# Weight and bias of the last norm as columns on the turned tiles, in a Mamba-and-MoE layer

## The chip, the cores and the metric

The kernel runs on one core of a Trainium2 chip. The metric is the device time of one execution in microseconds, the median of several runs. A profile is taken of one further execution, and its times are read against that execution's own time.

## The reference, cut to what matters

```python
xn = _layernorm(x)                                   # x: 4 batches of 1024 tokens, 128 wide
out = x + mamba(xn) + ffn(xn)                        # two branches on the same rows

def ffn(x):
    x = x + msa(layernorm(x) * ln1_w + ln1_b)        # 16 heads, scores over 1024 tokens
    h = layernorm(x) * ln2_w + ln2_b                 # the last norm, the one that is changed
    logits = h @ gate_w + gate_b                     # 8 experts
    one_hot = one_hot(argmax(logits))
    y = gelu(h @ w1[e]) @ w2[e]                      # for the expert e of each token, 512 wide
    return x + y
```

`ln2_w` and `ln2_b` have 128 numbers, one for each of the model's 128 columns. Two products use `h`: the one with `gate_w` and the one with `w1`. Everything is float32.

## The kernel before

The kernel is one program of six stages, one behind the other: projections, the shifts of the softmax, the main loop (attention scores and the scan side by side), the merge, the routing, and the experts. Within a stage each engine has its own list of instructions in program order, and semaphores join them. The order is written out by hand; there is no planner. The change lies in the merge and in the experts.

The merge takes the 32 tiles of 128 tokens in 4 batches of two chunks, a chunk being four tiles (512 rows). TensorE's list for a chunk is: the scan's output product for a batch (L1119, on its first chunk), the spread of the inverse softmax sums for the next chunk (L1139), and the attention's output product (L1128). Two batches behind, after the odd chunk, come the turns of the normed rows (L1149) and the gate products (L1156). VectorE divides the attention's rows by the spread sums (L1216), adds the residuals (L1224 into `x1`, L1227 into `total`), and then takes the second norm of the batch before (`second_norm`) and the moments of this one (L194, L197, L200). `RowNorm.rows` (L210, L213) writes the normed rows of a batch into `xn`; two more instructions over the batch's 128x1024 numbers multiply by `ln_w` and add `ln_b`, both held as 128 copies of a row, and write `hidden`. ScalarE takes the square root of the variances (L205) and copies the turned chunks from PSUM to `hT` (L1187), GpSimd adds `x1` to `total` (L1202). The last instruction of the merge adds `gate_b` to the gates (L1256).

Routing counts the tokens of each expert and gives each a slot. In the experts GpSimd scatters the rows of `hidden` to their slots in DRAM, in two shares of 16 tiles, and later gathers the results. 48 tiles of slots are loaded back; for each, TensorE turns the rows (L1434), VectorE copies the turned tile from PSUM to `rowsT` (L1493) and the expert's `w1` to a tile (L1491), TensorE makes the up product (L1441), ScalarE the gelu (L1479), TensorE the down product of the tile before (L1450), and VectorE copies that out (L1499).

The weights of the merge are loaded once, in the main loop, by SP's queue (`MergeLoads.load_weights`, L165 to L172); TensorE and VectorE wait for them in the merge.

Of the kernel before, what the change touches and what calls it, by code (L numbers as in the profile page):

```python
# [14 lines left out]
ALU = mybir.AluOpType  # L15
ACT = mybir.ActivationFunctionType
AX = mybir.AxisListType

P = 128
BATCH, SEQ, D = 4, 1024, 128  # L20
TOK = BATCH * SEQ
TILES = TOK // P
TPB = SEQ // P
# [25 lines left out]
EXPERTS, HID = 8, 512  # L49
# [100 lines left out]
class MergeLoads:  # L150


    def __init__(self, nc, ctx):
        sem = allocators(nc, ctx, "merge")[2]

        def sb(name, shape):
            return ctx.enter_context(nc.sbuf_tensor(f"merge_{name}", shape, F32, side="right"))

        self.w_proj = sb("w_proj", [P, D])
        self.w_out = sb("w_out", [P, SUBS, D])  # L160
        self.ln_w, self.ln_b = sb("ln_w", [P, D]), sb("ln_b", [P, D])
        self.gate_w, self.gate_b = sb("gate_w", [P, EXPERTS]), sb("gate_b", [P, EXPERTS])
        self.weights = sem("weights")

    def load_weights(self, eng, io):  # L165
        many = [(self.w_out[c * SUB_CH:(c + 1) * SUB_CH], io["L0_attn_W_out"].rearrange("(q p) d -> p q d", p=SUB_CH)) for c in range(N_HALF)]
        many += [(self.w_proj[:], io["L0_ffn_w_proj"]), (self.gate_w[:], io["L0_ffn_gate_w"])]
        many += [(t[:], io[n].rearrange("(o d) -> o d", o=1).to_broadcast([P, w])) for t, n, w in (
            (self.ln_w, "L0_ffn_ln2_w", D), (self.ln_b, "L0_ffn_ln2_b", D), (self.gate_b, "L0_ffn_gate_b", EXPERTS))]
        for dst, src in many:  # L170
            eng.dma_start(dst, src).then_inc(self.weights, 16)
        assert len(many) == MERGE_LOADS  # L172
# [889 lines left out]
def merge(nc, io, scratch, early, ident, y_gated, total, hidden, logits, w1, w2, expert_weights):  # L1062
# [3 lines left out]
    with ExitStack() as ctx:  # L1066
        sb, ps, sem = allocators(nc, ctx, "merge")
        w_proj, w_out = early.w_proj, early.w_out
        ln_w, ln_b, gate_w, gate_b = early.ln_w, early.ln_b, early.gate_w, early.gate_b
        weights = early.weights  # L1070
        xn = sb("xn", [P, TILES, D])
        x1 = sb("x1", [P, TILES, D])
# [5 lines left out]
        hT = [sb(f"hT{i}", [P, HALF]) for i in range(2)]  # L1078
        turn = [ps(f"turn{i}", [P, HALF]) for i in range(2)]
# [5 lines left out]
        x_rows = io["L0_attn_x"].rearrange("b (t p) d -> p (b t) d", p=P)  # L1085
        spread_ready, inverted, inverse_spread, yT_ready, attn_done, scan_done = (sem(n) for n in ("spread_ready", "inverted", "inverse_spread", "yT_ready", "attn_done", "scan_done"))
        x1_ready, scan_added = sem("x1_ready"), sem("scan_added")
        scaled, hidden_ready, h_turned, hT_ready, gated = (
            sem(n) for n in ("scaled", "hidden_ready", "h_turned", "hT_ready", "gated"))
        norm = RowNorm(sb, sem, "moe")  # L1090
        TPC = HALF // P
        CPB = TPB // TPC
# [17 lines left out]
        @block.tensor  # L1110
        def _(pe):
            def scan_products(b):
                if b:
                    pe.wait_ge(scan_added, b * CPB)
                for t in range(TPC):
                    for q in range(SUBS):
                        for c in range(CPB):
                            own = slice(c * SUB_CH, (c + 1) * SUB_CH)
                            mm = pe.matmul(scan[c][:, t * P:(t + 1) * P], y_gated[own, SUBS * b + q, t * P:(t + 1) * P],  # L1119
                                           w_out[own, q, :], start=q == 0, stop=q == SUBS - 1)  # L1120
                            if (t, q) == (TPC - 1, SUBS - 1):
                                mm.then_inc(scan_done, 1)

            def attn_product(c):
                pe.wait_ge(yT_ready, c + 1)
                for t in range(TPC):
                    b, tile = (c * TPC + t) // TPB, (c * TPC + t) % TPB
                    mm = pe.matmul(attn[c % 2][:, t * P:(t + 1) * P], yT[:, b, tile * P:(tile + 1) * P], w_proj[:], start=True, stop=True)  # L1128
                mm.then_inc(attn_done, 1)

            def spread_inverses(c):

                if c % CPB == 0:
                    pe.wait_ge(inverted, c // CPB + 1)
                if c >= 1:
                    pe.wait_ge(yT_ready, c)
                for t in range(TPC):
                    b, span = (c * TPC + t) // SPANS, (c * TPC + t) % SPANS
                    mm = pe.matmul(spread_inverse[:, t * P:(t + 1) * P], spread[:, span].rearrange("p h d -> p (h d)"),  # L1139
                                   inverse[:, b, :], start=True, stop=True)  # L1140
                mm.then_inc(inverse_spread, 1)

            def turn_hidden(c):
                if c % CPB == 0:
                    pe.wait_ge(hidden_ready, c // CPB + 1)
                if c >= 2:
                    pe.wait_ge(hT_ready, c - 1)
                for t in range(TPC):
                    mm = pe.transpose(turn[c % 2][:, t * P:(t + 1) * P], hidden[:, c * TPC + t, :], ident[:])  # L1149
                mm.then_inc(h_turned, 1)  # L1150

            def gates(c):
                pe.wait_ge(hT_ready, c + 1)
                for t in range(TPC):
                    at = (c * TPC + t) * EXPERTS
                    mm = pe.matmul(gate[:, at:at + EXPERTS], hT[c % 2][:, t * P:(t + 1) * P], gate_w[:], start=True, stop=True)  # L1156
                mm.then_inc(gated, 1)

            pe.wait_ge(spread_ready, 1)
            spread_inverses(0)  # L1160
            pe.wait_ge(weights, 16 * MERGE_LOADS)
            for c in range(CHUNKS + 2 * CPB):
                if c < CHUNKS:
                    if c % CPB == 0:
                        scan_products(c // CPB)
                    if c + 1 < CHUNKS:
                        spread_inverses(c + 1)
                    attn_product(c)

                if c % CPB == CPB - 1 and c >= 2 * CPB:  # L1170
                    own = range(c + 1 - 3 * CPB, c + 1 - 2 * CPB)
                    for k in own:
                        turn_hidden(k)
                    for k in own:
                        gates(k)

        @block.scalar
        def _(act):
            for b in range(BATCH):
                t = slice(b * TPB, (b + 1) * TPB)  # L1180
                act.dma_start(total[:, t, :], x_rows[:, t, :]).then_inc(x_loaded[b], 16)

            def copies(c):
                act.wait_ge(h_turned, c + 1)
                if c >= 2:
                    act.wait_ge(gated, c - 1)
                act.activation(hT[c % 2][:], turn[c % 2][:], ACT.Copy).then_inc(hT_ready, 1)  # L1187

            for b in range(BATCH):
                norm.root(act, b)  # L1190
                if b >= 1:
                    for c in range((b - 1) * CPB, b * CPB):
                        copies(c)
            for c in range((BATCH - 1) * CPB, CHUNKS):
                copies(c)
# [8 lines left out]
        @block.vector  # L1204
        def _(dve):
            rows = lambda t: t.rearrange("p (t d) -> p t d", t=TPC)
            wide = [P, TPB, D]

            def invert(b):
                dve.wait_ge(y_loaded[b], 32)  # L1210
# [16 lines left out]
                dve.tensor_tensor(total[:, tiles, :], rows(scan[c % 2][:]), total[:, tiles, :], ALU.add).then_inc(scan_added, 1)  # L1227

            def second_norm(b):
                tiles = slice(b * TPB, (b + 1) * TPB)  # L1230
                norm.rows(dve, xn, x1, b)
                dve.wait_ge(norm.rows_done, (b + 1) * TPB)
                dve.tensor_tensor(xn[:, tiles, :], xn[:, tiles, :], ln_w[:].unsqueeze(1).to_broadcast(wide), ALU.mult).then_inc(scaled, 1)
                dve.wait_ge(scaled, b + 1)
                dve.tensor_tensor(hidden[:, tiles, :], xn[:, tiles, :], ln_b[:].unsqueeze(1).to_broadcast(wide),
                                  ALU.add).then_inc(hidden_ready, 1)

            spans = ident[:].rearrange("p (h s) -> p s h", s=SPANS)
            dve.tensor_copy(spread[:], spans.unsqueeze(3).to_broadcast([P, SPANS, HEADS, DK])).then_inc(spread_ready, 1)
# [20 lines left out]
MERGE_LOADS = 7  # L1260
# [98 lines left out]
            dve.tensor_copy(tile_expert[:], clipped[:])  # L1359


def experts(nc, scratch, ident, hidden, slot, tile_expert, w1, w2, weights, total, result):

# [1 line left out]
    with ExitStack() as ctx:  # L1367
        sb, ps, sem = allocators(nc, ctx, "moe")
# [4 lines left out]
        BUF = 2  # L1373
# [113 lines left out]
        def _(dve):  # L1487
            def copy_rows(i, j):
                e = expert_of(dve, i, j)
                dve.wait_ge(up_done, i * TURN + j + 1)  # L1490
                dve.tensor_copy(w1_tile[j % BUF][:], w1[:, bass.ds(e * HID, HID)]).then_inc(w1_ready, 1)  # L1491
                dve.wait_ge(turned, i * TURN + j + 1 + TURN)
                dve.tensor_copy(rowsT[j % BUF][:], turn[j % BUF][:, 0:P]).then_inc(rowsT_ready, 1)  # L1493

            def copy_out(i, j):
                if j % LOAD == 0:
# [38 lines left out]
def layer(nc, io, out):  # L1535
    scratch = Scratch(nc)
    with ExitStack() as ctx:
# [25 lines left out]
        with tail:  # L1563
# [18 lines left out]
                expert_weights = tail.enter_context(nc.semaphore("expert_weights"))  # L1582
                merge(nc, io, scratch, early, ident, y_gated, total, hidden, logits, w1, w2, expert_weights)
            route(nc, logits, slot, tile_expert)
            experts(nc, scratch, ident, hidden, slot, tile_expert, w1, w2, expert_weights, total, out)


# [22 lines left out]
```

## Time and profile before

| | us |
|---|---|
| median of 3 runs (lowest to highest) | 1379.94 (1379.74 to 1379.99) |
| the profiled execution | 1379.5 |
| its span | 1377.8 |
| busy: TensorE / VectorE / ScalarE / GpSimd | 1158.5 / 1166.0 / 1048.3 / 114.7 |

The merge lies between 1133 and 1212 us of the span, the routing between 1212 and 1225, and the experts behind them. Times in rows are microseconds from the span's start unless they are marked ns. A row of the timeline gives start, duration, engine, line, operation, what is written from what is read, and in square brackets the idle time before it with what ended it. Consecutive instructions of one kind are one row with their count; a product in float32 appears as two matmul records. PEclk is the granted clock of TensorE: 1.00 is 2.4 GHz and 0.50 is 1.2 GHz.

### The profile page before, as it was taken

What the parts mean: (1) busy time and instruction counts of PE and PEld (TensorE: products, weight loads), DVE (VectorE), ACT (ScalarE), POOL (GpSimd) and SP (SyncE); (2) the same over time, 40 slices, a digit from 0 to 9 for tenths busy, and PEclk for the clock granted to TensorE, in tenths of its full rate; (3) what the DMA queues carried; (4) which work ended last, traced back from release to release, by engine and by line L of the source; (5) the groups of instructions that cost most, each with busy time, mean ns of one, the idle gap of its engine ahead of it and who ended that gap; (6) DMA issues with size and microseconds to landing.
All of it is one profiled execution on the core that took longest, in us unless ns stands there. A gap on an engine that the chain in (4) does not pass through costs nothing. (4 is left out here: it accounts for less than half of the span.)

```text
span 1377.8 us, 19808 instructions
## 1 busy us (share of the span) xinstructions
PE 1158.5 (84%) x6200; PEld 380.4 (28%) x6201; DVE 1166.0 (85%) x2119; ACT 1048.3 (76%) x1357; POOL 114.7 (8%) x117
## 2 busy tenths in 40 slices
PE   5577588999999969999999999999999976726991
PEld 2233111222222211111111111111111116616991
DVE  7988488999999989999999999999999975933441
ACT  5668488999999979999999999999999970101320
POOL 0011410000000000000000000000000001135034
PEclk9789555555555579999999999999999998757995
DMA  5488792211121046777867577776667509003223
GB/s 171 135 269 268 279 224 54 46 26 45 47 46 32 16 125 153 171 162 174 206 159 182 133 170 184 177 183 146 155 152 173 118 21 301 3 19 96 67 86 99
DMA packets 91867, 181.60 MB, mean 132 GB/s; under 512 B 17952, under 2 KB 50272, under 8 KB 88416
## 3 DMA queue, kind: packets, MB, share of 16 engines
q1 hardware_dynamic: 85568, 174.17, 49.4%
q0 software_dynamic: 2048, 4.20, 1.0%
q10 hardware_dynamic: 4160, 2.10, 0.6%
q8 instruction: 47, 0.77, 0.3%
q14 instruction: 44, 0.36, 0.1%
HBM read 136.91 MB, written 43.52 MB: 131 GB/s over the span
## 5 line engine op out<-in xcount | busy, mean ns | idle before, releaser
L948 ACT ACTIVATE main_prob<-main_score 128x1024 f32<-128x1024 f32 x512 | 490.4, 1041 | 27.2 <-PE main_score L963 27.2
L795 DVE CUSTOM_DVE_ANT_0 max_over<-max_second,max_over 128x512 f32<-128x512 f32 x512 | 313.1, 706 | 19.9 <-ACT max_over L789 19.9
L789 ACT ACTIVATE max_over<-max_gap 128x512 f32<-128x512 f32 x512 | 305.3, 598 | 32.2 <-PE max_second L777 25.2
L963 PE MATMUL main_score<-q_stack,k_stack 96*128 96x512 bf16 x1024 | 289.0, 385 | 45.6 <-ACT main_prob L948 32.1
L776 PE MATMUL max_gap<-k_max,q_max 32*128 32x512 bf16 x512 | 296.0, 581 | 27.1 <-PEq L223 15.5
L777 PE MATMUL max_second<-k_max,q_max 32*128 32x512 bf16 x512 | 307.5, 603 | 0.0
L1011 DVE TENSOR_TENSOR_SCAN main_state<-main_decay,main_state 128x1024 f32<-128x1024 f32 x128 | 292.6, 2286 | 15.4 <-ACT main_decay L940 13.4
L976 PE MATMUL main_head_out<-main_prob,main_v_cols 128*32 128x512 f32 x2048 | 273.5, 606 | 1.3 <-ACT main_prob L948 0.6
L963 PEld LDWEIGHTS main_score<-q_stack,k_stack 96*128 96x128 bf16 x1024 | 68.8, 97 | 384.4 <-ACT main_prob L948 288.7
L1026 DVE TENSOR_TENSOR main_state<-main_state,scan_c_rows 128x1024 f32<-128x1024 f32 x128 | 155.7, 1216 | 0.0
L1020 DVE TENSOR_TENSOR main_state<-scan_u,scan_b_rows 128x1024 f32<-128x1024 f32 x128 | 153.4, 1198 | 0.0
L940 ACT ACTIVATE main_decay<-scan_dt,a_rates 128x1024 f32<-128x1024 f32 x128 | 144.7, 1131 | 0.0
L776 PEld LDWEIGHTS max_gap<-k_max,q_max 32*128 32x128 bf16 x512 | 50.9, 100 | 270.4 <-issue 257.0
L1479 ACT ACTIVATE moe_act_T<-moe_up 128x512 f32<-128x512 f32 x48 | 28.7, 598 | 90.1 <-PE moe_up L1441 90.1
L976 PEld LDWEIGHTS main_head_out<-main_prob,main_v_cols 128*32 128x32 f32 x2048 | 40.8, 108 | 111.4 <-issue 83.1
L990 PE MATMUL main_scan_out<-main_state,main_pick 128*32 128x512 f32 x512 | 68.2, 604 | 0.0
L405 PE MATMUL proj_ring<-proj_xnT,proj_w_in 128*128 128x512 f32 x64 | 35.2, 692 | 22.0 <-ACT proj_xnT L487 18.5
L795 DVE DVE_READ_ACCUMULATOR2_ANT max_top<- 128x1 f32 x512 | 52.8, 103 | 0.0
L1441 PE MATMUL moe_up<-moe_rowsT,moe_w_tile 128*128 128x128 f32 x384 | 52.6, 281 | 0.2 <-DVE moe_rowsT L1493 0.2
L922 POOL COPY main_v_cols<-scan_v_rows 128x256 f32<-128x256 f32 x16 | 6.4, 401 | 552.1 <-PE main_head_out L976 552.1
L1450 PE MATMUL moe_down<-w,moe_act_T 128*128 x384 | 51.8, 278 | 0.1
L777 PEld LDWEIGHTS max_second<-k_max,q_max 32*128 32x128 bf16 x512 | 51.0, 100 | 0.0
(153 smaller groups left out, 864.6 us busy)
## 6 DMA issues: line engine op xcount, KB each, us to landing
scan_dt<-dt SPq DMA_DIRECT2D x64, 512.0 KB, 5.2
scan_u<-u SPq DMA_DIRECT2D x64, 512.0 KB, 6.7
k_stack<-k_parts SPq DMA_DIRECT2D x48, 192.0 KB
q_stack<-q_parts SPq DMA_DIRECT2D x16, 576.0 KB
q_max<-q_parts SPq DMA_DIRECT2D x32, 256.0 KB
zgate<-proj_zg SPq DMA_DIRECT2D x8, 512.0 KB, 4.8
xconv<-proj_xc SPq DMA_DIRECT2D x8, 512.0 KB, 5.2
dt<-proj_dt SPq DMA_DIRECT2D x8, 512.0 KB, 4.5
```

Of the source, the lines that this page charges most:

```text
L776: pe.matmul(gap[n % BUFFERS][:], q_max[other, cols], k_max[other, h, :], start=True, stop=True)
L777: pe.matmul(second[n % BUFFERS][:], q_max[own, cols], k_max[own, h, :], start=True, stop=True).then_inc(scored, 1)
L789: act.activation(over[n % BUFFERS][:], gap[n % BUFFERS][:], ACT.Relu).then_inc(gap_cut, 1)
L795: dve.tensor_tensor_reduce(out=over[n % BUFFERS][:], in0=second[n % BUFFERS][:], in1=over[n % BUFFERS][:], op0=ALU.add, op1=ALU.max, scale ...
L940: act.activation(decay[:], dt[m % SPREAD][:], ACT.Exp, scale=a_rates[:, h, col:col + 1]).then_inc(decay_done, 1)
L948: act.activation(prob[step % PROBS][:, x % 2 * 2:x % 2 * 2 + 2, :], score[x % 2][:], ACT.Exp, scale=SCALE).then_inc(exp_done, 1)
L963: mm = pe.matmul(score[x % 2][:, k, :], k_stack[g][:, h * SEQ + m * P:h * SEQ + (m + 1) * P], q_stack[g][:, h * SEQ + c * HALF:h * SEQ + ( ...
L976: mm = pe.matmul(head_out[h * VCOL:(h + 1) * VCOL, :], v_cols[g][:, m, h, :], prob[step % PROBS][:, h, :], start=m == 0, stop=m == TPB - 1)
L990: mm = pe.matmul(scan_out[row:row + 32, :], pick[:, at:at + 32], state[(2 * y + k) % RING][:, c * HALF:(c + 1) * HALF], start=r == 0, stop ...
L1011: dve.tensor_tensor_scan(h[:], decay[:], h[:], 0.0, ALU.mult, ALU.add).then_inc(scan_done, 1)
L1020: dve.tensor_tensor(state[n % RING][:], u[m % SPREAD][:], b_rows[i // HALVES % 2][:, half, :], ALU.mult).then_inc(ub_done, 1)
L1026: dve.tensor_tensor(h[:], h[:], c_rows[n // (HALVES * TILES_I) % 2][:, half, :], ALU.mult).then_inc(hc_done, 1)
```

## The change

The two instructions of `second_norm` behind the row norm go, and the row norm writes `hidden` without weight and bias. These are applied where a turned tile is copied out of PSUM, since there the model's column lies on the partition and each is one number per partition: in the merge inside ScalarE's copy to `hT`, in the experts inside VectorE's copy to `rowsT`, which becomes a `tensor_scalar` with a product and an addition. `ln_w` and `ln_b` are loaded as columns of 128x1. TensorE's turns wait for the row norm's own semaphore, and ScalarE waits for the merge's weights at the start of the stage.

```diff
-        self.ln_w, self.ln_b = sb("ln_w", [P, D]), sb("ln_b", [P, D])
+        self.ln_w, self.ln_b = sb("ln_w", [P, 1]), sb("ln_b", [P, 1])
...
-        many += [(t[:], io[n].rearrange("(o d) -> o d", o=1).to_broadcast([P, w])) for t, n, w in (
-            (self.ln_w, "L0_ffn_ln2_w", D), (self.ln_b, "L0_ffn_ln2_b", D), (self.gate_b, "L0_ffn_gate_b", EXPERTS))]
+        many += [(t[:], io[n].rearrange("(p o) -> p o", o=1)) for t, n in ((self.ln_w, "L0_ffn_ln2_w"), (self.ln_b, "L0_ffn_ln2_b"))]
+        many += [(self.gate_b[:], io["L0_ffn_gate_b"].rearrange("(o d) -> o d", o=1).to_broadcast([P, EXPERTS]))]
...
             def turn_hidden(c):
                 if c % CPB == 0:
-                    pe.wait_ge(hidden_ready, c // CPB + 1)
+                    pe.wait_ge(norm.rows_done, (c // CPB + 1) * TPB)
...
         def _(act):
+            act.wait_ge(weights, 16 * MERGE_LOADS)
             for b in range(BATCH):
...
-                act.activation(hT[c % 2][:], turn[c % 2][:], ACT.Copy).then_inc(hT_ready, 1)
+                act.activation(hT[c % 2][:], turn[c % 2][:], ACT.Identity, bias=ln_b[:], scale=ln_w[:]).then_inc(hT_ready, 1)
...
             def second_norm(b):
-                tiles = slice(b * TPB, (b + 1) * TPB)
-                norm.rows(dve, xn, x1, b)
-                dve.wait_ge(norm.rows_done, (b + 1) * TPB)
-                dve.tensor_tensor(xn[:, tiles, :], xn[:, tiles, :], ln_w[:].unsqueeze(1).to_broadcast(wide), ALU.mult).then_inc(scaled, 1)
-                dve.wait_ge(scaled, b + 1)
-                dve.tensor_tensor(hidden[:, tiles, :], xn[:, tiles, :], ln_b[:].unsqueeze(1).to_broadcast(wide),
-                                  ALU.add).then_inc(hidden_ready, 1)
+                norm.rows(dve, hidden, x1, b)
...
-                dve.tensor_copy(rowsT[j % BUF][:], turn[j % BUF][:, 0:P]).then_inc(rowsT_ready, 1)
+                dve.tensor_scalar(rowsT[j % BUF][:], turn[j % BUF][:, 0:P], early.ln_w[:], early.ln_b[:], ALU.mult, ALU.add).then_inc(rowsT_ready, 1)
```

In VectorE's list, around the norm of batch 2 (the moments of batch 3 are the rows with L194 to L200 below it), stood before:

```order
L210 RECIPROCAL merge_moe_rstd<-merge_moe_std 128x8
L213 TENSOR_SCALAR merge_xn<-merge_x,merge_moe_mean_var,merge_moe_rstd 128x128 x8
L1233 TENSOR_TENSOR merge_xn<-merge_xn,merge_ln_w 128x1024
L1235 TENSOR_TENSOR hidden<-merge_xn,merge_ln_b 128x1024
L194 BN_STATS merge_moe_stats<-merge_x 128x6 x8
L197 BN_AGGR merge_moe_mean_var<-merge_moe_stats 128x2 x8
L200 TENSOR_SCALAR merge_moe_var<-merge_moe_mean_var 128x8
```

and stand now:

```order
L210 RECIPROCAL merge_moe_rstd<-merge_moe_std 128x8
L213 TENSOR_SCALAR hidden<-merge_x,merge_moe_mean_var,merge_moe_rstd 128x128 x8
L194 BN_STATS merge_moe_stats<-merge_x 128x6 x8
L197 BN_AGGR merge_moe_mean_var<-merge_moe_stats 128x2 x8
L200 TENSOR_SCALAR merge_moe_var<-merge_moe_mean_var 128x8
L210 RECIPROCAL merge_moe_rstd<-merge_moe_std 128x8
L213 TENSOR_SCALAR hidden<-merge_x,merge_moe_mean_var,merge_moe_rstd 128x128 x8
```

The pair is gone from between the rows and the moments, in each of the four batches; the rest of the list keeps its order.

ScalarE's list from the merge's start to the experts' first gelu now reads:

```order
L205 ACT_TABLE_LOAD
L205 ACTIVATE merge_moe_std<-merge_moe_var 128x8 x2
L1187 ACTIVATE merge_hT<-merge_turn,merge_ln_b,merge_ln_w 128x512 x2
L205 ACTIVATE merge_moe_std<-merge_moe_var 128x8
L1187 ACTIVATE merge_hT<-merge_turn,merge_ln_b,merge_ln_w 128x512 x2
L205 ACTIVATE merge_moe_std<-merge_moe_var 128x8
L1187 ACTIVATE merge_hT<-merge_turn,merge_ln_b,merge_ln_w 128x512 x4
```

The copies have two more operands each; no instruction is added, moved or taken away here, and the one table load stands where it stood.

## Rows read from the trace of the kernel before

**Rows 1.** Chain of waits, one piece: start us, us, engine, tile, line.

```profile
1251.13 0.30 DVE moe_rowsT L1493
```

**Rows 2.** Timeline of all engines, end of the merge.

```profile
1211.54 0.42 DVE L1256 TENSOR_TENSOR logits<-merge_gate,merge_gate_b 128x256 f32<-128x256 f32 x1 [5.47 <-PE merge_gate L1156]
```

**Rows 3.** Busy time by engine in one stretch, first moments to last norm.

```profile
1156.50:1206.10 49.60, 36.93 (x352) 34.92 (x352) 43.83 (x132) 3.98 (x10) 8.89 (x7) 0.83 0.33 100
```

**Rows 4.** The tile of the weight: duration ns min/median/max, first and last start us.

```profile
L1233 DVE TENSOR_TENSOR merge_xn<-merge_xn,merge_ln_w x4: 1224/1226/1226, 1169.4 to 1203.6; 128x1024 f32<-128x1024 f32 x4
L171 SPq DMA_DIRECT2D merge_ln_w<-in_L_ffn_ln_w_dram x1: 431/431/431, 594.4 to 594.4; - x1
...
DMA to landing us min/median/max: 6.8/6.8/6.8
```

**Rows 5.** Timeline of the merge, 1165 to 1190 us, VectorE and TensorE.

```profile
1166.27 3.08 DVE L213 TENSOR_SCALAR merge_xn<-merge_x,merge_moe_mean_var,merge_moe_rstd 128x128 f32<-128x128 f32 x8
...
1170.65 1.23 DVE L1235 TENSOR_TENSOR hidden<-merge_xn,merge_ln_b 128x1024 f32<-128x1024 f32 x1
...
1171.79 1.64 DVE L194 BATCH_NORM_STATS2 merge_moe_stats<-merge_x 128x6 f32<-128x128 f32 x8
...
1175.72 1.97 PE L1139 MATMUL merge_spread_inverse<-merge_inverse,merge_spread 128*128 128x128 f32 x8 [3.71 <-DVE merge_yT L1216]
...
1179.41 0.69 DVE L1224 TENSOR_TENSOR merge_x<-merge_attn,merge_xn 128x512 f32<-128x512 f32 x1 [1.00 <-PE merge_attn L1128]
...
1182.38 5.47 PE L1119 MATMUL merge_scan<-merge_w_out,y_gated 64*128 64x128 f32 x64
...
1187.78 1.16 PE L1139 MATMUL merge_spread_inverse<-merge_inverse,merge_spread 128*128 128x128 f32 x8
...
1188.77 0.17 DVE L200 TENSOR_SCALAR merge_moe_var<-merge_moe_mean_var 128x8 f32<-128x8 f32 x1
...
1188.97 0.69 DVE L1216 TENSOR_TENSOR merge_yT<-merge_yT,merge_spread_inverse 128x512 f32<-128x512 f32 x1
```

**Rows 6.** Timeline, three rows earlier in the merge, TensorE and VectorE.

```profile
1160.46 1.16 PE L1139 MATMUL merge_spread_inverse<-merge_inverse,merge_spread 128*128 128x128 f32 x8
...
1162.65 0.69 DVE L1224 TENSOR_TENSOR merge_x<-merge_attn,merge_xn 128x512 f32<-128x512 f32 x1 [0.31 <-PE merge_attn L1128]
...
1166.18 3.84 PE L1119 MATMUL merge_scan<-merge_w_out,y_gated 64*128 64x128 f32 x64 [1.67 <-DVE total L1227]
```

**Rows 7.** Busy time by engine in three stretches; behind POOL the granted clock.

```profile
1166.20:1170.00 3.80, 3.80 (x65) 3.68 (x65) 3.73 (x10) 0.00 (x0) 1.27 (x1) 1.00 1.11 332
1172.00:1175.70 3.70, 0.01 (x1) 0.01 (x1) 3.67 (x20) 0.21 (x1) 0.00 (x0) 1.00 0.01 4
1182.80:1186.00 3.20, 3.20 (x34) 3.20 (x34) 3.13 (x8) 0.00 (x0) 0.00 (x0) 0.50 0.00 0
```

**Rows 8.** Timeline, the last two batches at the end of the merge.

```profile
1201.41 2.14 DVE L213 TENSOR_SCALAR merge_xn<-merge_x,merge_moe_mean_var,merge_moe_rstd 128x128 f32<-128x128 f32 x8
...
1201.67 3.58 PE L1156 MATMUL merge_gate<-merge_gate_w,merge_hT 128*128 128x8 f32 x16 [1.07 <-ACT merge_hT L1187]
...
1206.12 1.97 PE L1149 MATMUL merge_turn<-ident,hidden 128*128 128x128 f32 x8 [0.86 <-DVE hidden L1235]
```

**Rows 9.** Single lines: duration ns min/median/max, first and last start us.

```profile
L1187 ACT ACTIVATE merge_hT<-merge_turn x8: 579/595/597, 1179.8 to 1208.1; 128x512 f32<-128x512 f32 x8
...
L476 ACT ACTIVATE proj_hT<-proj_th,proj_ln_b,proj_ln_w x8: 771/779/804, 18.9 to 117.2; 128x512 f32<-128x512 f32 x8
...
L657 DVE COPY proj_w_qk<-proj_w_qkv x2: 267/268/268, 16.1 to 16.3; 128x128 f32<-128x128 f32 x2
...
L213 DVE TENSOR_SCALAR merge_xn<-merge_x,merge_moe_mean_var,merge_moe_rstd x32: 330/335/1286, 1166.3 to 1203.2; 128x128 f32<-128x128 f32 x32
```

**Rows 10.** Timeline of the expert loop, one conversion and the product on it.

```profile
1288.71 0.28 DVE L1493 COPY moe_rowsT<-moe_turn 128x128 f32<-128x128 f32 x1
...
1289.18 1.06 PE L1441 MATMUL moe_up<-moe_rowsT,moe_w_tile 128*128 128x128 f32 x8
```

More of the change, by code:

```diff
@@ L1087, in merge @@
         x1_ready, scan_added = sem("x1_ready"), sem("scan_added")
-        scaled, hidden_ready, h_turned, hT_ready, gated = (
-            sem(n) for n in ("scaled", "hidden_ready", "h_turned", "hT_ready", "gated"))
+        h_turned, hT_ready, gated = (sem(n) for n in ("h_turned", "hT_ready", "gated"))
         norm = RowNorm(sb, sem, "moe")
@@ L1206, in _ @@
             rows = lambda t: t.rearrange("p (t d) -> p t d", t=TPC)
-            wide = [P, TPB, D]
             def invert(b):
@@ L1359, in _, with experts @@
             dve.tensor_copy(tile_expert[:], clipped[:])
-def experts(nc, scratch, ident, hidden, slot, tile_expert, w1, w2, weights, total, result):
+def experts(nc, scratch, early, ident, hidden, slot, tile_expert, w1, w2, weights, total, result):
     with ExitStack() as ctx:
@@ L1584, in layer @@
             route(nc, logits, slot, tile_expert)
-            experts(nc, scratch, ident, hidden, slot, tile_expert, w1, w2, expert_weights, total, out)
+            experts(nc, scratch, early, ident, hidden, slot, tile_expert, w1, w2, expert_weights, total, out)
 _INS = ["L0_attn_x", "L0_attn_W_in", "L0_attn_conv_w", "L0_attn_conv_b", "L0_attn_W_x", "L0_attn_W_dt", "L0_attn_b_dt",
```

## The prediction

> **What bounds the kernel now.** I read the chain of waits first. Its pieces start in the experts, with the scatter of rows, and it holds one conversion of a turned tile on VectorE [rows 1]; from there the end is set by the scatter, by TensorE and by the gather of rows, and the change touches none of these but that conversion. The chain is not followed back further, so I went back by the timeline. The merge ends when VectorE adds the gate bias at 1211.54, after 5.47 us of waiting for the last gate products [rows 2], and routing begins behind that. Nothing in routing or the experts waits for anything older than the merge, so a microsecond taken off the merge's end comes off the span.
>
> What sets the merge's end is read from two engines. From the first moments to the last norm VectorE is busy 43.83 of 49.60 us, TensorE 36.93 [rows 3]. VectorE goes through its list almost without a pause, and TensorE, in a list of its own, hands it products at a few points. So I walk both lists and ask at each meeting point which one is late.
>
> **The change part by part.**
>
> The pair on VectorE. Per batch a product with the weight and an addition of the bias go, 1.23 us each over 128x1024, four times each [rows 4]. In batch 0 the eight row instructions end at 1166.27 + 3.08 = 1169.35; the moments of batch 1 follow at 1171.79, which is 0.09 before the addition's end at 1170.65 + 1.23 [rows 5]. Without the pair they start at 1169.26, so one pair is worth 2.53 us, four are worth 10.1. Not all of it reaches the end:
>
> 1. After batch 0. The moments, the next inversion and the division come 2.53 us earlier, and so does TensorE's spread of inverses for chunk 6, which waited 3.71 us for them: 1175.72 becomes 1173.19 [rows 5]. Its idle time shrinks to 1.18 us. Before it the clock was still 1.00 through that idle stretch [rows 7], then fell, and the spread took 1.97 us instead of 1.16 [rows 5, 6]. Ahead of an earlier scan product TensorE was idle 1.67 us, and the clock stayed at 1.00 [rows 6, 7]. I therefore take the 2.4 GHz level here: from the spread to the residual add 2.19 us (1160.46 to 1162.65) [rows 6] where it was 3.69 (1175.72 to 1179.41) [rows 5]. That gives 1.50 more: both engines are 4.03 early.
>
> 2. After batch 1. VectorE saves its second 2.53 and would finish the moments of batch 2 (1188.77 + 0.17 = 1188.94) at 1188.94 - 4.03 - 2.53 = 1182.38. But the division behind them needs chunk 7's spread of inverses, and it started at 1188.97, right at the end of both [rows 5]. TensorE's list in between, from the turns to that spread, gets no shorter; it gets one copy on ScalarE longer by 0.18 (below). The scan product in it ran 5.47 us, 3.2 of them at 0.50 [rows 5, 7], against 3.84 at full clock [rows 6]. The turns and gate products stand ahead of it as before, so I keep 5.47. The division then starts at 1188.97 - 4.03 + 0.18 = 1185.12. The shift is 3.85, and the second pair's gain is lost to TensorE.
>
> 3. After batch 2. Nothing but VectorE and ScalarE's root stands on the path: another 2.53, together 6.38. The root of batch 3 comes that much earlier, and the copies of chunks 4 and 5 behind it on ScalarE too. The gate products of these chunks begin at 1201.67 - 6.38 + 0.18 = 1195.47 and take 3.58 us, up to 1199.05 [rows 8].
>
> 4. After batch 3. VectorE's rows end at 1201.41 + 2.14 - 6.38 = 1197.17, so the last turns, which stood at 1206.12 behind the pair [rows 8], now wait for TensorE itself until 1199.05. The shift is 7.07: 0.69 of the fourth pair's 2.53 arrives.
>
> The copy on ScalarE. Copies of 128x512 from PSUM take 595 ns; the same shape from PSUM with a column as weight and one as bias takes 779 [rows 9], so 0.18 more, eight times. Two stand on the path (chunk 0, counted in 2, and chunk 6, at the end); the one of chunk 4 is in 3 and 4; the others lie under the products of the neighbouring chunk. The last leaves 7.07 - 0.18 = 6.89. Bounds: 771 to 804 ns were measured, so 0.18 to 0.21. The build puts no table load between root and copy, as the listing of ScalarE shows.
>
> The conversion in the experts. A copy of 128x128 from PSUM takes 0.28 us [rows 10]. A conversion from PSUM with two columns is not in the trace. From below, the copy's own 0.28. From SBUF such an instruction has a median of 335 ns against 268 for a copy of that shape, +0.07; its slowest took 1286 ns [rows 9]. I take 0.35, by the medians, and keep 0.28 and 1.29 as ends. In the loop the copy at 1288.71 ends 0.19 us before TensorE's product on it at 1289.18 [rows 10], so 0.07 is hidden 47 times and only the first, on the chain [rows 1], pays: 6.89 - 0.07 = 6.8. If that cover were gone, each 0.1 us would cost 4.8 us over 48 tiles.
>
> The loads. Weight and bias come as 128 pieces of 4 bytes instead of 128 rows; they were issued at 594.4 and landed in 6.8 us, and the first use was at 1169.4 [rows 4]. Now ScalarE waits for them at the start of the merge, ahead of the four loads of x and the roots; by then they have been there for over 500 us, so I price it at nothing. Bounds: the bytes saved, which nobody waits for, and, if the small pieces held up the next scan loads on SP's queue for as long as one landing took, 6.8 us lost.
>
> **The sum.** The profiled execution took 1379.5 us, 1.7 of them outside its span of 1377.8. Less 6.8 that is 1372.7; the median of the runs shown is 0.4 higher, and the forecast goes with it: 1379.94 - 6.8 = 1373.1.
>
> **The rivals.**
>
> A. The clock does not fall in the last scan product. For it: TensorE's idle stretches shrink. Against it: the products just ahead are the same. It gives 5.47 - 3.84 = 1.63 more, 8.4 in all: 1371.5. If the last turns and gates ran at full clock too, it would be still less, but they stand behind idle stretches as before.
>
> B. TensorE takes more. The shorter idle stretch in 1 still ends at 1.2 GHz (1.50 lost), which gives 1374.6; if the scan product also ran wholly at that level, 7.68 instead of 5.47, 2.2 more go: 1376.8. For it: the clock was at 0.50 in most of the end of the merge. Against it: 1.67 us of idling did not cost the clock [rows 6].
>
> C. Slower: the conversion meets GpSimd. One row instruction on VectorE was held to 1286 ns [rows 9]: eight took 3.08 us where GpSimd's addition ran 1.27 us beside them, and 2.14 in the last batch [rows 5, 7, 8]. In the experts GpSimd issues 16 scatters of the second share and 16 gathers of the first beside the loop. Were 32 conversions held to 1.29 instead of 0.28, with 0.19 hidden, that is 32 x (1.29 - 0.28 - 0.19) = 26 us, less 6.8: 1399. It decides from 9.6 / 32 + 0.19 = 0.49 us more per conversion, 0.77 us each. Against it: the held instructions read SBUF, the conversion reads PSUM. The Trainium skill ("SBUF — State Buffer", section "Who interferes with whom") lists tensor_scalar among the operations that can take the port pair that VectorE shares with GpSimd, and whoever comes second waits; by that rule alone this rival would hold. "VectorE: DVE Perf Modes", section "Mode 2×_2P — use both read ports for one tensor", restricts this form to operands in SBUF, and by that the sum stays.
>
> D. No change: the 4-byte loads hold up the main loop by the 6.8 us above, 1379.9. Against it: five hundred microseconds in which a late load can be caught up.
>
> **How the numbers follow.** Forecast 0.60, A 0.22, B 0.11, C 0.03, D 0.04. The range from 1370.3 to 1375.8 holds the forecast, A with 1.2 us below it for a clock that stays up longer, and the near end of B. Less than 0.2% (2.8 us, about what a measurement of this kernel tells from no change) is D and the far end of B: same 0.05; slower 0.03; faster 0.92.
>
> **What would show it.** Right: no L1233 and L1235; the spread of inverses of chunk 6 about 2.5 us earlier and about 1.2 us long; VectorE idle some 2.7 us for TensorE ahead of the division of chunk 7; the last turns right behind the gate products, with no wait for VectorE; copies of 0.78 us; conversions near 0.35; the expert loop's period unchanged. Wrong: that division without a wait (then the second pair counts, as in A), the spread still at 1.97 (B), TensorE waiting in the expert loop for the conversion (C), or a main loop that ends later than before (D).

## The result and the profile after

| | before | after |
|---|---|---|
| median of 7 runs each (lowest to highest), us | 1379.74 (1378.49 to 1381.16) | 1374.57 (1372.21 to 1377.38) |
| ratio, 95% interval | | 0.9959 (0.9949 to 0.9968) |
| profiled execution / its span, us | 1379.5 / 1377.8 | 1377.38 / 1375.7 |

The change takes 5.2 us off, where 6.8 was forecast. The profiled execution of after is the slowest of its seven, so the ledger goes by stages and not by spans. First the head of its page: instructions, then busy time by engine.

```profile
span 1375.7 us, 19800 instructions
...
PE 1162.9 (85%) x6200; PEld 380.3 (28%) x6201; DVE 1163.2 (85%) x2111; ACT 1049.6 (76%) x1357; POOL 114.7 (8%) x117
```

Busy times hardly tell the change: the pair took 9.8 us with it (eight times 1.23) and 48 conversions brought 5.9 back, and VectorE has only 2.8 us less, because stages that the change does not touch differ by the rest (a cast in the projections took 1.4 us more). What tells it is where each meeting point of the two lists came. In the timeline of after, the merge from the rows of batch 0 to the gate bias (VectorE, TensorE, one row of ScalarE) reads:

```profile
1168.68 3.08 DVE L213 TENSOR_SCALAR hidden<-merge_x,merge_moe_mean_var,merge_moe_rstd 128x128 f32<-128x128 f32 x8
1171.68 1.64 DVE L194 BATCH_NORM_STATS2 merge_moe_stats<-merge_x 128x6 f32<-128x128 f32 x8
...
1175.61 1.13 PE L1138 MATMUL merge_spread_inverse<-merge_inverse,merge_spread 128*128 128x128 f32 x8 [1.20 <-DVE merge_yT L1215]
...
1178.11 1.45 ACT L1187 ACTIVATE merge_hT<-merge_turn,merge_ln_b,merge_ln_w 128x512 f32<-128x512 f32 x2 [3.80 <-PE merge_turn L1148]
...
1180.82 5.47 PE L1118 MATMUL merge_scan<-merge_w_out,y_gated 64*128 64x128 f32 x64
...
1187.41 0.69 DVE L1215 TENSOR_TENSOR merge_yT<-merge_yT,merge_spread_inverse 128x512 f32<-128x512 f32 x1 [2.73 <-PE merge_spread_inverse L1138]
...
1197.77 3.58 PE L1155 MATMUL merge_gate<-merge_gate_w,merge_hT 128*128 128x8 f32 x16 [2.07 <-ACT merge_hT L1187]
1200.99 1.76 PEld L1148 LDWEIGHTS merge_turn<-ident,hidden 128*128 128x128 f32 x8
1201.21 1.95 PE L1148 MATMUL merge_turn<-ident,hidden 128*128 128x128 f32 x8
...
1206.79 0.42 DVE L1249 TENSOR_TENSOR logits<-merge_gate,merge_gate_b 128x256 f32<-128x256 f32 x1 [7.33 <-PE merge_gate L1155]
```

The moments stand right behind the rows, the pair is gone [rows 5]. The spread of chunk 6 waits 1.20 us instead of 3.71 and takes 1.13 instead of 1.97. The scan product still takes 5.47, and now VectorE stands idle 2.73 us for TensorE ahead of the division of chunk 7, where it came without a wait [rows 5]. The last turns follow the gate products with no wait, where they waited 0.86 for VectorE [rows 8]. The gate bias comes at 1206.79 instead of 1211.54 [rows 2].

The ledger by stages, from the two timelines (us):

| stretch | before | after | difference | forecast |
|---|---|---|---|---|
| first instruction of the merge | at 1133.7 | at 1135.2 | +1.5 | 0 |
| from there to the root reciprocal of batch 0 (L210) | 32.34 | 33.29 | +0.95 | 0 |
| root reciprocal of batch 0 to gate bias ("merge" below) | 45.50 | 38.34 | -7.16 | -6.89 |
| gate bias to first turn of the experts | 39.1 | 39.2 | +0.1 | 0 |
| first turn to the start of the last copy out of the experts ("loop" below) | 96.7 | 99.4 | +2.7 | +0.07 |
| behind the loop | 30.4 | 30.3 | -0.1 | 0 |

The merge gave a little more than forecast, and the expert loop, priced at 0.07, took 2.7 back: -4.5 together, against -5.2 of the medians. The late start of the merge is scatter of that execution: in the profiles of eight kernels with the column loads it lay at 1131.9 to 1135.3, in six with the old loads at 1133.7 to 1137.8. So is the longer way to batch 0's root reciprocal: 31.5 to 33.9 us in the eight, 31.8 to 33.3 in the six.

In the loop it is the conversion's tile that tells. Columns as in [rows 4]: durations in ns, first and last start in us. Of after:

```profile
L1486 DVE TENSOR_SCALAR moe_rowsT<-moe_turn,merge_ln_w,merge_ln_b x48: 392/405/410, 1246.4 to 1341.5; 128x128 f32<-128x128 f32 x48
```

The copy it replaces had a median of 283 ns, so it is 0.12 us longer. One turn of the loop is eight tiles (not to be mixed up with TensorE's turns of rows); the starts of the gelu give the period of each (us, third turn):

```
before             1.90 1.82 1.89 1.94 1.90 1.90 2.16 2.21  sum 15.72
after              1.91 1.90 1.98 1.97 1.91 1.97 2.20 2.21  sum 16.05
```

Three of the eight tiles are 0.07 to 0.09 longer, two more 0.03 and 0.04. Over turns 2 to 5 the sum rises from 63.16 to 64.58, 0.36 per turn or 0.044 per tile, some 2.1 over 48. The rest of the 2.7 lies mainly in the first turn (15.22 and 15.94), which scatters from one execution to the next (below). In the six profiles with the plain copy and no other change in the loop, the whole loop took 96.7 to 98.3 us, in the three with the longer conversion and no other change 99.2 to 100.4. Where the 0.19 us of cover went is seen on the weight loads. The timeline of after, one late tile:

```profile
1285.42 0.41 DVE L1486 TENSOR_SCALAR moe_rowsT<-moe_turn,merge_ln_w,merge_ln_b 128x128 f32<-128x128 f32 x1
...
1285.88 0.97 PEld L1434 LDWEIGHTS moe_up<-moe_rowsT,moe_w_tile 128*128 128x128 f32 x8
1285.89 1.15 PE L1434 MATMUL moe_up<-moe_rowsT,moe_w_tile 128*128 128x128 f32 x8
```

and of before, the load that stands ahead of the product of [rows 10]:

```profile
1289.07 0.97 PEld L1441 LDWEIGHTS moe_up<-moe_rowsT,moe_w_tile 128*128 128x128 f32 x8
```

In before the conversion ended at 1288.99, and the up product's first weight load started 0.08 later, not 0.19: the prediction had measured to the matmul record. In after the load starts 0.05 behind the conversion's end, and the product right with it, with no load hidden ahead (1.15 instead of 1.06 us). Between a conversion's end and that load there were 0.07 us or less in 4 of the 48 tiles of before (median 0.16), and in 18 of 48 of after. An estimate from these loads: 0.12 more, set against what each tile of turns 2 to 5 of before had above a floor of 0.05, comes through in part of the tiles and adds up to 0.7 us, half of the 1.42 measured. The other half cannot be read off the loads tile by tile.

### The profile page after: what moved, and what is told of

Its sections match the earlier page's. It is cut to its first block and busy times, and to the rows that moved or that the text cites. A ratio compares the mean times of both kernels' runs of the same rounds, so it can differ in the third digit from the quotient of the medians.

```text
span 1375.7 us, 19800 instructions
## 1 busy us (share of the span) xinstructions
PE 1162.9 (85%) x6200; PEld 380.3 (28%) x6201; DVE 1163.2 (85%) x2111; ACT 1049.6 (76%) x1357; POOL 114.7 (8%) x117
## 5 line engine op out<-in xcount | busy, mean ns | idle before, releaser
L1434 PEld LDWEIGHTS moe_up<-moe_rowsT,moe_w_tile 128*128 128x128 f32 x384 | 48.0, 196 | 2.3 <-issue 1.2
```

The lines of the kernel that those rows point to most:

```text
L1434: mm = pe.matmul(up[j % BUF][:, c * P:(c + 1) * P], w1_tile[j % BUF][:, c * P:(c + 1) * P], rowsT[j % BUF][:], start=True, stop=True)
```

## The experiments

"Merge" and "loop" are the two stretches of the ledger; "turns" are the sums of eight tile periods of turns 2 to 5. Ratios are to runs of the kernel before beside them (medians 1379.69 us for the three of copy and conversion and VectorE's load alone, 1380.15 for the others below it in the table), with the 95% interval.

| kernel | median us (runs) | ratio | merge | loop | turns |
|---|---|---|---|---|---|
| after | 1374.57 (7) | 0.9959 (0.9949 to 0.9968) | 38.34 | 99.4 | 16.31 16.05 16.02 16.20 |
| copy in experts | 1372.41 (5) | 0.9953 (0.9940 to 0.9967) | 36.70 | 98.3 | 15.84 15.70 15.79 15.87 |
| conversion alone | 1382.50 (10) | 1.0014 (1.0002 to 1.0026) | 45.35 | 99.2 | 16.18 16.00 16.14 16.36 |
| conversion on ScalarE | 1372.08 (5) | 0.9951 (0.9938 to 0.9965) | 36.71 | 97.7 | 15.93 15.55 15.70 15.78 |
| VectorE's load ahead | 1371.90 (5) | 0.9945 (0.9931 to 0.9958) | 36.70 | 96.7 | 15.72 15.56 15.55 15.60 |
| TensorE's load ahead | 1372.77 (4) | 0.9945 (0.9931 to 0.9959) | 38.33 | 97.2 | 15.81 15.66 15.80 15.67 |
| turns later | 1375.40 (7) | 0.9966 (0.9952 to 0.9979) | 35.97 | 100.4 | 16.29 16.06 16.03 16.20 |
| turns later, VectorE's load ahead | 1371.13 (6) | 0.9936 (0.9924 to 0.9947) | 36.97 | 95.9 | 15.72 15.56 15.55 15.59 |
| all three | 1369.19 (6) | 0.9925 (0.9912 to 0.9937) | 36.43 | 95.9 | 15.49 15.48 15.48 15.47 |

The kernels with one pair gone were each run once, for their profiles; turns 2 to 5 of before sum to 15.84, 15.72, 15.76 and 15.84.

**The plain copy back in the experts.**

```diff
-                dve.tensor_scalar(rowsT[j % BUF][:], turn[j % BUF][:, 0:P], early.ln_w[:], early.ln_b[:], ALU.mult, ALU.add).then_inc(rowsT_ready, 1)
+                dve.tensor_copy(rowsT[j % BUF][:], turn[j % BUF][:, 0:P]).then_inc(rowsT_ready, 1)
```

> The changed kernel, but the experts turn their rows with the plain copy of before; weight and bias are left out there. The expert loop (first turn to last copy out) took 96.7 us before and 99.4 after. If the longer conversion (0.40 against 0.28 us) costs that 2.7, the loop is back at 96.7 and the time is 2.7 below the changed kernel's, near 1372, ratio about 0.994. If the 2.7 comes from moved buffers or from one execution to the next, the loop stays near 99.4 or scatters, and the ratio is the changed kernel's 0.996.

The turns fall back to 15.70 to 15.87, those of before, and 3 of 48 tiles have a load at 0.07 us or less behind the conversion. The whole loop fell only to 98.3, since its first turn took 16.73. The medians put the kernel 2.2 us under after, with intervals that overlap almost wholly. So the cost of the longer conversion is read from the steady turns: 0.35 us for each. The profile also showed something not looked for: the last scan product ran at full clock, and the merge took 36.70. Its timeline:

```profile
1176.79 3.84 PE L1118 MATMUL merge_scan<-merge_w_out,y_gated 64*128 64x128 f32 x64
...
1181.76 0.69 DVE L1215 TENSOR_TENSOR merge_yT<-merge_yT,merge_spread_inverse 128x512 f32<-128x512 f32 x1 [1.11 <-PE merge_spread_inverse L1138]
```

The merge's code is that of after. Its division still waits for TensorE, 1.11 us instead of 2.73. What of the 2.2 us is due to this and not to the conversion, the medians cannot tell.

**The conversion alone, in the kernel before.**

```diff
-                dve.tensor_copy(rowsT[j % BUF][:], turn[j % BUF][:, 0:P]).then_inc(rowsT_ready, 1)
+                dve.tensor_scalar(rowsT[j % BUF][:], turn[j % BUF][:, 0:P], early.ln_w[:, 0:1], early.ln_b[:, 0:1], ALU.mult, ALU.add).then_inc(rowsT_ready, 1)
```

> The kernel before, with only the conversion changed: weight and bias applied a second time, from the first column of their rows, with the same instruction as in the changed kernel. If the conversion costs 2.7 us, the loop takes 99.4 and the time is 1382.5, ratio 1.002. If moved buffers or chance cost it, the loop takes 96.7 and the ratio is 1.000.

The turns rise to 16.00 to 16.36, by 0.38 us each, 18 of 48 tiles have a load at 0.07 us or less, and the ratio 1.0014 has its interval above 1. With the run before it, the steady turns settle from both sides that the conversion takes some 2 us back over the loop's six turns.

**The conversion on ScalarE.**

```diff
+            def convert(i, j):
+                act.wait_ge(turned, i * TURN + j + 1 + TURN)
+                act.activation(rowsT[j % BUF][:], turn[j % BUF][:, 0:P], ACT.Identity, bias=early.ln_b[:], scale=early.ln_w[:]).then_inc(rowsT_ready, 1)
...
-                dve.wait_ge(turned, i * TURN + j + 1 + TURN)
-                dve.tensor_scalar(rowsT[j % BUF][:], turn[j % BUF][:, 0:P], early.ln_w[:], early.ln_b[:], ALU.mult, ALU.add).then_inc(rowsT_ready, 1)
```

> The changed kernel with the conversion moved from VectorE to ScalarE, ahead of the gelu of the tile before. ScalarE is idle some 1.3 us per tile; the conversion is priced at 0.5 us there. If VectorE's chain (copy out, register load, weight tile, conversion) is what the longer conversion stretches, the loop takes 96.7 or less, as each tile has 0.3 to 0.4 less on VectorE, and the time is 1372 or below (ratio 0.994 or less). If ScalarE becomes late with the gelu, the loop is longer than 99.4.

```profile
L1470 ACT ACTIVATE moe_rowsT<-moe_turn,merge_ln_b,merge_ln_w x48: 449/458/459, 1243.8 to 1336.2; 128x128 f32<-128x128 f32 x48
```

This row of the conversion's tile shows an instruction still longer than VectorE's, and yet the turns take 15.55 to 15.93: of the 48 tiles only the first, with nothing ahead of it, has its load less than 1 us behind the conversion. The whole loop took 97.7, with a first turn of 16.39, where 96.7 was expected. The duration alone does not set the cost; what matters is where the instruction stands in a chain of two engines.

**VectorE's register load ahead of the copy out.** The number of the next tile's expert, which sets where `w1` is copied from, is read before the copy out and not behind it (seven of eight tiles).

```diff
+                e = expert_of(dve, i, 0)
                 for j in range(TURN):
-                    copy_rows(i, j)
+                    copy_rows(i, j, e)
+                    if j + 1 < TURN:
+                        e = expert_of(dve, i, j + 1)
```

> The changed kernel with VectorE's register load of the next tile's expert ahead of the copy out, for 7 of 8 tiles: its 0.6 us then lie in VectorE's wait for TensorE. If VectorE's chain holds the loop, this takes back the 2.7 or more: loop 96.7 or less, ratio 0.994. If TensorE's own sequencer is the cause, nothing changes: loop 99.4, ratio 0.996.

Its timeline, one tile from the copy out to the next up product's load:

```profile
1288.22 0.29 DVE L1491 COPY moe_out<-moe_down 128x128 f32<-128x128 f32 x1 [0.94 <-PE moe_down L1443]
1288.43 0.42 DVE L1483 COPY moe_w_tile<-w 128x512 f32 x1
...
1288.77 0.40 DVE L1485 TENSOR_SCALAR moe_rowsT<-moe_turn,merge_ln_w,merge_ln_b 128x128 f32<-128x128 f32 x1
...
1289.92 0.97 PEld L1434 LDWEIGHTS moe_up<-moe_rowsT,moe_w_tile 128*128 128x128 f32 x8
```

In after the weight copy came 0.63 us behind the end of the copy out, and in most tiles that idle time is put down to issue. One of them, of after:

```profile
1285.98 0.29 DVE L1492 COPY moe_out<-moe_down 128x128 f32<-128x128 f32 x1 [0.15 <-PE moe_down L1443]
1286.90 0.43 DVE L1484 COPY moe_w_tile<-w 128x512 f32 x1 [0.63 <-issue]
```

With the load ahead the weight copy follows at once. The conversion ends 0.75 us ahead of the load, in the middle 0.74 over all tiles. The six tiles still at the floor are the first of each turn, whose load was not moved. The turns, 15.55 to 15.72, are shorter than those of before, with the longer conversion in place.

**TensorE's register load ahead of the turn and the up product.**

```diff
+                    below = (i, j - 2) if j >= 2 else (i - 1, TURN + j - 2)
+                    e = expert_of(pe, *below) if j >= 2 or not first else None
                     turn_rows(i, j)
...
-                        product_down(*((i, j - 2) if j >= 2 else (i - 1, TURN + j - 2)))
+                        product_down(*below, e)
```

> The changed kernel with TensorE's register load of the down product's expert ahead of the turn and the up product. If TensorE's sequencer, held at the wait for the conversion, is what makes the longer conversion felt, the steady turns of eight tiles go back from 16.0-16.3 to 15.7-15.8 us. If VectorE's chain is it, they stay at 16.0 or more.

The turns fall to 15.66 to 15.81, although 26 of 48 tiles are at the floor. So TensorE does wait for the conversion here too, in more tiles than in after, and the turns are shorter all the same: a count of tiles at the floor does not give the cost. The two runs together fit a limit that is the whole ring: conversion, up product, TensorE's register load, down product, copy out, VectorE's register load, weight copy, conversion. That taking a piece out on either side gives the time back is measured; no run shortened the products, the copy out or the weight copy.

**One pair gone at a time, in the kernel before.** For batch 0 (the others likewise; the semaphores' counts follow):

```diff
+                if b == 0:
+                    norm.rows(dve, hidden, x1, b)
+                    return
                 norm.rows(dve, xn, x1, b)
```

> The kernel before without the pair of batch 0 alone (its weight and bias are left out, all else is as before). From batch 0's row norm to the gate bias it took 45.2 us before. The prediction's step 1 gives 2.53 + 1.50 less, through to the end: 41.2, with TensorE's spread of inverses of chunk 6 about 1.16 long instead of 1.97. If the clock still falls there, 42.7. If the last scan product also stays at full clock, 39.6.

> The kernel before without the pair of batch 1 alone. Step 2 says that TensorE is as late there: 45.2, with VectorE idle some 2.5 us ahead of the division of chunk 7. If VectorE alone set the pace, 42.7.

> The kernel before without the pair of batch 2 alone. Step 3 says that its whole 2.53 arrives: 42.7. If TensorE held this place too, 45.2.

> The kernel before without the pair of batch 3 alone. Step 4 says that only TensorE's wait of 0.86 ahead of the last turns goes: 44.3. If VectorE alone set the pace, 42.7.

Times from the root reciprocal of batch 0, in us; "to root" is the root reciprocal of the batch named:

| kernel | time (1 run) | to root 1 | to root 2 | to root 3 | merge | last scan product |
|---|---|---|---|---|---|---|
| before | 1377.15 | 14.77 | 26.72 | 35.12 | 45.50 | 5.47 |
| pair of batch 0 gone | 1377.54 | 10.62 | 22.04 | 30.44 | 40.81 | 3.84 |
| pair of batch 1 gone | 1379.74 | 14.06 | 24.80 | 33.19 | 43.56 | 3.84 |
| pair of batch 2 gone | 1379.64 | 14.49 | 25.91 | 31.79 | 42.16 | 3.84 |
| pair of batch 3 gone | 1382.26 | 14.30 | 26.66 | 35.06 | 44.40 | 5.47 |
| after | | 10.62 | 22.75 | 28.63 | 38.34 | 5.47 |
| copy in experts (its merge is that of after) | | 10.62 | 21.12 | 27.00 | 36.70 | 3.84 |

The single times scatter by more than the effects; the positions are what is read. Without the first pair root 1 comes 4.15 earlier than in before, and the spread of chunk 6 runs at full clock with a shorter wait, as its timeline shows:

```profile
1175.78 1.13 PE L1139 MATMUL merge_spread_inverse<-merge_inverse,merge_spread 128*128 128x128 f32 x8 [1.19 <-DVE merge_yT L1218]
```

How much of the 4.15 is clock changes with the execution. In the five profiles with this pair (before, the conversion alone, and batches 1, 2 and 3) the spread waited the same 3.71 or 3.72 us and then took 1.23 to 2.05, and root 1 stood at 14.06 to 14.77. So the first pair is worth 3.44 to 4.15, and before lies at the upper end. The shortest, in the kernel without batch 1's pair:

```profile
1177.66 1.23 PE L1139 MATMUL merge_spread_inverse<-merge_inverse,merge_spread 128*128 128x128 f32 x8 [3.71 <-DVE merge_yT L1218]
```

Without the third, the stretch from root 2 to root 3 falls from 8.40 to 5.88, by 2.52. Without the fourth, the merge is 1.10 shorter. Of the 0.47 that root 1 was early, from a shorter spell at the low clock, only 0.06 is left at roots 2 and 3, so the pair itself is worth 1.04, a little more than the wait of 0.86. Its last turns stand behind the gate products:

```profile
1205.61 3.58 PE L1158 MATMUL merge_gate<-merge_gate_w,merge_hT 128*128 128x8 f32 x16 [1.06 <-ACT merge_hT L1189]
1208.84 1.76 PEld L1151 LDWEIGHTS merge_turn<-ident,hidden 128*128 128x128 f32 x8
1209.05 1.95 PE L1151 MATMUL merge_turn<-ident,hidden 128*128 128x128 f32 x8
```

Without the second, 1.94 go, and nearly all of it on TensorE's side: the scan product began 0.29 earlier and took 1.63 less. Its division of chunk 7 waits for TensorE:

```profile
1189.00 0.69 DVE L1218 TENSOR_TENSOR merge_yT<-merge_yT,merge_spread_inverse 128x512 f32<-128x512 f32 x1 [1.34 <-PE merge_spread_inverse L1139]
```

What the second pair is worth hangs on that scan product, and two rows of the table tell how much, since both have 10.62 at root 1 and 3.84 in the scan product. With the second pair (batch 0's gone) root 2 stands 11.42 behind root 1 and the division has no wait for TensorE; without it (copy in experts) it stands 10.50 behind, with a wait of 1.11. So with the scan product at full clock the pair gives 0.92, net of the longer copy on ScalarE. With 5.47, as in before and after, it gives nothing: the lead over before is 4.15 at root 1 and 3.97 at root 2.

**Turns and gates of batches 0 and 1 behind the last attention product.** With them out of TensorE's way ahead of the scan product and the spread of chunk 7, the second pair's gain should arrive.

```diff
-                if c % CPB == CPB - 1 and c >= 2 * CPB:
-                    own = range(c + 1 - 3 * CPB, c + 1 - 2 * CPB)
+                if c % CPB == CPB - 1 and c >= CHUNKS - 1:
+                    for b in range(c // CPB - 2 if c >= CHUNKS else 0, c // CPB - 1):
+                        own = range(b * CPB, (b + 1) * CPB)
```

> The changed kernel with TensorE's turns and gate products of batches 0 and 1 behind the last attention product, no longer ahead of the last scan product. If TensorE's list is what eats the second pair's gain, the division of chunk 7 starts right behind VectorE's moments, and the scan product runs 3.84 us in every execution, as no gate products stand ahead of it: from batch 0's root reciprocal to the gate bias about 36 us, where the changed kernel took 38.3 with the scan product at 5.47 and its variants 36.7 with it at 3.84. Time near 1372.5. If the second pair's gain is lost to VectorE itself, it stays at 36.7 to 38.3. If the heap of turns behind the last attention product holds up the square root of batch 2 or the last turns, it is longer than 38.3.

The division now follows VectorE's own moments with no wait, and another engine is late next: VectorE waits for ScalarE's root behind the copies. Its timeline:

```profile
1182.31 1.16 PE L1138 MATMUL merge_spread_inverse<-merge_inverse,merge_spread 128*128 128x128 f32 x8
...
1183.84 0.17 DVE L200 TENSOR_SCALAR merge_moe_var<-merge_moe_mean_var 128x8 f32<-128x8 f32 x1
1183.92 0.68 DVE L1216 TENSOR_TENSOR merge_yT<-merge_yT,merge_spread_inverse 128x512 f32<-128x512 f32 x1
...
1187.86 0.20 DVE L210 RECIPROCAL merge_moe_rstd<-merge_moe_std 128x8 f32<-128x8 f32 x1 [0.48 <-ACT merge_moe_std L205]
```

Behind that TensorE works almost without a pause through turns and gates that were spread out in after, the last ones at the low clock (two gate products of 3.58 us each). The merge is 35.97, 0.73 under the 36.70 that after's order gives where the scan product runs at full clock. But the same merge took 36.97 and 36.43 in the two kernels below, as the gate products of batch 1 took 2.49 us here and 3.50 and 2.96 there, so the 0.73 is no more than this scatter. In the time (1375.40) none of it is seen, and its interval and after's overlap: whether this order alone gains is open. What did hold in all three is the scan product, 3.84 us with no gate products ahead of it.

**The edits together.** First turns later with VectorE's load ahead, then with TensorE's load ahead as well; the edits are those above, the last adds:

```diff
+                    e = expert_of(pe, *below) if j >= 2 or not first else None
```

> Turns later and VectorE's load ahead together. If the two are independent: merge as in the run with the turns later, expert loop as with the load ahead (steady turns 15.55 to 15.75), time near 1370.5, ratio 0.993.

> Turns later, VectorE's load ahead and TensorE's load ahead. If TensorE's load holds nothing once VectorE's chain is shorter, the same as without it, 1370.5; if it is the next limit, steady turns below 15.55.

With both loads ahead the steady turns take 15.47 to 15.49. TensorE is busy there in 63.00 of 63.00 us (1262 to 1325), and no wait of it shows, so what remains may be its own work; it was busy 62.99 of 63.00 in before too, so the busy time does not settle that. This kernel has the lowest median of the study, 0.9925 of before against the 0.9959 of the change; 1369.19 us lies 1.9 under the kernel without TensorE's load ahead, and their intervals overlap.

## Why the prediction was right or wrong

1. Step 1 held: root 1 came 4.15 earlier where 4.03 was forecast, with the wait of 1.2 and the spread at 2.4 GHz that it named. Its clock term of 1.50 was read from one execution; against all five profiles with the pair the step is worth 3.44 to 4.15, so the close match is in part luck. Rival B, which left that spread at 1.2 GHz, fell in every profile without the first pair.
2. Step 2 held in the profile of after: root 2 comes 3.97 earlier (forecast 3.85), and VectorE waits 2.73 us for TensorE (some 2.7 forecast). But its term of 5.47 for the scan product is not fixed by the code. It took 5.47 in before, after and three other kernels, and 3.84 in nine, among them three with after's merge unchanged. Rival A, priced at 1.63, is thus an execution of the same kernel and not another kernel: 38.34 or 36.70, a difference of 1.64. Where it takes 3.84, "the second pair's gain is lost to TensorE" holds only in part: 0.92 of its 2.53 arrives.
3. Step 3 held: root 3 comes 6.49 earlier (6.38), and the third pair alone gave 2.52 (2.53).
4. Step 4 held in kind: the turns follow the gates without a wait, and the copy with two columns took 774 ns against 595, +0.18 as forecast. The merge's end came 7.16 earlier, 0.27 more than the 6.89: 0.11 of that stood at root 3 already, and the last turns began 3.44 us behind the start of the gate products, not 3.58.
5. The term that failed is the conversion in the experts, "so 0.07 is hidden 47 times". Two errors are in it. The size: from PSUM the two columns cost 0.12, not the 0.07 of SBUF. The cover: 0.19 was read from the conversion's end to the matmul record of one tile, but the engine first loads the weights, and that load, which waits for the conversion, stood 0.08 behind it, against a floor of 0.05. Over all tiles of before the middle was 0.16, or 0.11 above the floor, so 0.12 more runs out in part of them. The step's own fallback, 4.8 us for each 0.1 uncovered, was too dear: 0.12 would have cost 5.8 by it, and 2 to 2.7 was measured, since only some tiles lost their cover. The period that the prediction expected unchanged rose by 0.36 us per eight tiles.
6. Rival C fell: with GpSimd's scatters and gathers beside them no conversion of after took more than 410 ns, far from the 0.77 us at which it would decide. The Trainium skill ("VectorE: DVE Perf Modes", section "Mode 2×_2P — use both read ports for one tensor") restricts that form to operands in SBUF; the 410 ns agree.
7. Rival D fell: the column loads were issued at 595.9 and landed in 6.0 us, and the merge began no later in the kernels that have them.

The forecast time is 1.5 us too early. In the profile the loop's 2.6 us over its forecast outweigh the 0.27 that the merge gave beyond it; the rest is within what single executions scatter. That the merge came out so near its forecast is in part luck of the two profiles compared, which both had the scan product at 5.47: of the five profiles with after's merge two took 38.3 us and three 36.7.

## What to carry to other kernels

Where work of two engines alternates, take a long instruction out meeting point by meeting point and ask who is late next; four equal pairs, taken one at a time, were worth 3.44 to 4.15, nothing to 0.92 (by the clock in the scan product), 2.52 and 1.04 us here. In a steady loop read the slack round the whole ring, from an instruction's end to the weight load that waits for it and through every register load, and over all tiles instead of one. A register load that needs nothing from the ring belongs outside it.

## What was not expected of the hardware

- A tensor_scalar with two column operands over 128x128 takes 335 ns from SBUF (a copy 268) [rows 9] and 405 from PSUM (a copy 283).
- On ScalarE a 128x128 tile from PSUM with two columns takes 458 ns, and 128x512 takes 774. The Trainium skill ("ScalarE: Activation LUTs", section "What ACT_TABLE_LOAD costs") gives about 93 ns for each such operand; the 179 ns between 595 and 774 agree.
- The clock in the last scan product and in the first turn of the experts changes from execution to execution: 3.84 or 5.47 us for the one. The other took 15.2 to 17.0 us; in before TensorE was granted 0.50 until 1254.0, 3.3 us after the first turn, and in the kernel with the turns later until 1249.5, 6.4 us after it. This scatter of 1.5 to 2 us is as large as the effect of the conversion, which is why the steady turns decide and not the whole loop.
